# Three-chunk groups and a first transfer that holds the table and the two odd chunks

**Profile.** The page is one execution under the profiler, slowest core; times in us unless marked ns, Lnnn a source line. Parts: engine busy times, 40 slices in busy tenths (PEclk is TensorE's granted clock), DMA queues, the critical chain, the costliest instruction groups (busy, mean ns, idle before and its releaser), DMA issues.

```text
span 73.6 us, 1395 instructions
## 1 busy us (share of the span) xinstructions
PE 53.0 (72%) x515; PEld 11.2 (15%) x515; DVE 39.4 (54%) x81; ACT 29.1 (40%) x35; POOL 5.0 (7%) x14
## 2 busy tenths in 40 slices
PE   0439999667866966786697679669766966879950
PEld 0111111100101010011101001100100110015920
DVE  0004585467448546744854684476458447649920
ACT  6205055145325513531552354155235414526520
POOL 7940000000000000000000000000000000005000
PEclk9999999999999999999999999999999999999999
DMA  1899999999999999999999999999999999970000
GB/s 14 281 408 367 409 405 419 437 432 428 419 419 437 432 423 409 428 428 428 409 432 428 423 409 432 423 423 414 432 419 432 409 432 419 417 303 2 9 0 1
DMA packets 4041, 26.67 MB, mean 362 GB/s; under 512 B 452, under 2 KB 584, under 8 KB 1096
## 3 DMA queue, kind: packets, MB, share of 16 engines
q1 hardware_dynamic: 4040, 26.65, 87.9%
HBM read 26.65 MB, written 0.00 MB: 362 GB/s over the span
## 4 chain that ended last, share of the span: by engine, by line
DMA 72%; DVE 12%; PE 8%; SPq 2%; issue 2%; ACT 0%; DVEq 0%
DMA xw<-groups 72%; DVE sq L211 9%; PE emb L256 3%; PE fin L256 3%; DVE fsq L208 2%; PE h L315 2%; SPq L160 1%; SPq L158 1%; SPq L157 1%; SPq L156 1%; ACT sig L203 0%; PE emb L315 0%; DVEq L225 0%; DVE y L251 0%; PE sums L256 0%
## 5 line engine op out<-in xcount | busy, mean ns | idle before, releaser
L191 ACT ACTIVATE sq<-xw 128x1024 f32<-128x1024 f32 x24 | 25.4, 1060 | 39.1 <-DMA xw<-groups 39.1
L256 PE MATMUL emb<-sq,gz 128*18 128x512 f32 x192 | 26.6, 624 | 15.5 <-DVE gz L231 13.6
L211 DVE TENSOR_TENSOR sq<-xw 128x1024 f32<-128x1024 f32 x24 | 29.2, 1218 | 0.0
L256 PE MATMUL emb<-xw 128*17 128x512 f32 x192 | 26.2, 613 | 0.0
L208 DVE SCALAR_TENSOR_TENSOR fsq<-xw 128x64 f32<-128x64 f32 x24 | 5.4, 226 | 24.7 <-DMA xw<-groups 24.5
L256 PEld LDWEIGHTS emb<-sq,gz 128*18 128x18 f32 x192 | 4.0, 97 | 37.0 <-ACT sq L191 33.3
L256 PEld LDWEIGHTS emb<-xw 128*17 128x17 f32 x192 | 3.7, 98 | 18.1 <-DMA xw<-groups 17.2
L180 POOL TENSOR_TENSOR sqe<-xe 128x512 f32<-128x512 f32 x1 | 1.0, 1039 | 62.5 <-DMA xe<-ends 62.5
L231 DVE TENSOR_REDUCE gz<-fsq 128x4 f32<-128x64 f32 x24 | 5.1, 214 | 0.0
L208 DVE SCALAR_TENSOR_TENSOR fsqe<-par 128x32 f32<-128x32 f32 x1 | 0.2, 194 | 6.3 <-DMA par<-params 6.3
L259 PE MATMUL emb<-ones,pick 32*128 32x512 bf16 x1 | 0.6, 604 | 2.4 <-POOL ones L174 2.4
(11 more groups left out here) (39 smaller groups left out, 12.2 us busy)
## 6 DMA issues: line engine op xcount, KB each, us to landing
xw<-groups SPq DMA_DIRECT2D x23, 1058.0 KB, 8.7
xw<-groups SPq DMA_DIRECT2D x2, 529.0 KB, 4.2
xe<-ends SPq DMA_DIRECT2D x2, 256.0 KB, 9.1
par<-params SPq DMA_DIRECT2D x1, 119.0 KB, 4.6
out<-y SPq DMA_DIRECT2D x1, 2.0 KB
```

Source lines behind the costliest of these rows:

```text
L191: nc.scalar.activation(sq[:, r, a:b], xw[:, r, a:b], ACT.Square).then_inc(act_squared, 1)
L211: nc.vector.tensor_tensor(dst, src, src, ALU.mult).then_inc(dve_squared, 1)
L256: return nc.tensor.matmul(acc, weights, data, start=False, stop=True, skip_group_check=True)
```

**Starting point.**

| what | value |
|---|---|
| time, median of 3 (lowest to highest) | 75.19 us (75.09 to 75.37) |
| the profiled execution: its own time, and its span | 75.39 us, 73.6 us |
| DMA: bytes, packets, mean rate | 26.67 MB, 4041, 362 GB/s |
| transfers: 23 groups; 2 halves; 2 odd chunks; the table | 1058.0 KB; 529.0 KB; 256.0 KB; 119.0 KB |
| busy TensorE, VectorE, ScalarE, GpSimd | 53.0, 39.4, 29.1, 5.0 us |
| shares of the chain: DMA, VectorE, TensorE | 72%, 12%, 8% |
| granted TensorE clock, mean of the span | 1.0 |
| last vector operation on the odd chunks (L242), 128x512 | 0.73 us, from 68.86 us |

**Reference program.**

```python
# input_data: 512 x 12500, factors: 12500 x 16, W1: 128 x 16, W2: 64 x 128, W3: 1 x 64
x_reg = input_data @ W_lin.T + b_lin
emb = input_data @ factors
sum_squared = jnp.square(emb.sum(axis=1))
squared_sum = (jnp.square(input_data) @ jnp.square(factors)).sum(axis=1)
h = jax.nn.relu(emb @ W1.T + b1)
h = jax.nn.relu(h @ W2.T + b2)
dnn_out = h @ W3.T + b3
x = x_reg + 0.5 * (sum_squared - squared_sum)[:, None] + dnn_out
x = 0.5 + jax.nn.sigmoid(x) * 5.0
```

**Patch.** The group has three chunks in place of four, so there are 32 groups in eight laps over the four slots, and a partition's row is 6,348 bytes in place of 8,464. Table, odd chunks and their weights are one first transfer with rows of 5,044 bytes. The odd chunks are squared and multiplied at the start, into the same bank as all others. In a group ScalarE squares two chunks and VectorE one, after its work on the factors. At the end one ReLU of the second layer goes to VectorE.

```diff
-GROUP = TILES
+GROUP = 3
 XW = GROUP * B
 ROW = XW + GROUP * W
-
-FIRST = ROW // 2
 RING = 4
-LAPS = 6
+LAPS = 8
 
 GROUPS = LAPS * RING
 assert GROUPS * GROUP + 2 == CHUNKS
-ENDS = 2
-SQUARES = ((0, XW // 2), (XW // 2, XW))
+HEAD = 2
+
+SHARE = 2 * B
 
 
...
-C_ONE = C_PAIR + TILES
-C_END = C_ONE + 1
-C_ALL = C_END + 2 * W
+C_WHEAD = C_PAIR + TILES
+C_HEAD = C_WHEAD + HEAD * W
+C_ALL = C_HEAD + HEAD * B
...
-        ge = sb("ge", [P, 2])
+        sqh = sb("sqh", [P, HEAD, B])
+        fsqh = sb("fsqh", [P, HEAD, E])
+        gzh = sb("gzh", [P, HEAD, ROWS])
...
+            sp.dma_start(par[:, :], first).then_inc(first_loaded, 16)
             for n in range(GROUPS):
                 if n >= RING:
                     sp.wait_ge(embedded, n - RING + 1)
                     sp.wait_ge(act_squared, n - RING + 2)
                     sp.wait_ge(dve_squared, n - RING + 2)
-                if n == 0:
-                    sp.dma_start(xw[:, 0, 0:FIRST], groups[0, :, 0:FIRST]).then_inc(first_loaded, 16)
-                    sp.dma_start(xw[:, 0, FIRST:ROW], groups[0, :, FIRST:ROW]).then_inc(loaded[0], 16)
-                    sp.dma_start(par[:, :], params).then_inc(par_loaded, 16)
-                else:
-                    sp.dma_start(xw[:, n % RING, :], groups[n]).then_inc(loaded[n % RING], 16)
-            for t in range(ENDS):
-                sp.dma_start(xe[:, t, :], ends[t]).then_inc(end_loaded[t], 16)
+                sp.dma_start(xw[:, n % RING, :], groups[n]).then_inc(loaded[n % RING], 16)
             sp.wait_ge(y_done, 1)
             sp.dma_start(out.rearrange("(q b) -> q b", b=BLOCK), y[::QUAD, :]).then_inc(stored, 16)
             sp.wait_ge(stored, 16)
...
-            nc.gpsimd.memset(sq[:, RING - 1, 0:XW // 2], 0.0).then_inc(act_squared, 1)
-            nc.gpsimd.memset(sq[:, RING - 1, XW // 2:XW], 0.0).then_inc(dve_squared, 1)
+            nc.gpsimd.memset(gzh[:, :, :], 0.0).then_inc(gzh_zeroed, 1)
+            nc.gpsimd.memset(sq[:, RING - 1, 0:SHARE], 0.0).then_inc(act_squared, 1)
+            nc.gpsimd.memset(sq[:, RING - 1, SHARE:XW], 0.0).then_inc(dve_squared, 1)
             nc.gpsimd.memset(gz[:, 0:EARLY, :], 0.0).then_inc(squares_used, EARLY)
             nc.gpsimd.memset(gz[:, EARLY, :], 0.0).then_inc(g_done, 1)
-            pool.wait_ge(end_loaded[1], 16)
-            nc.gpsimd.tensor_tensor(sqe[:, 1, :], xe[:, 1, :], xe[:, 1, :], ALU.mult).then_inc(last_squared, 1)
...
-            a, b = SQUARES[0]
             act.wait_ge(first_loaded, 16)
+            nc.scalar.activation(sqh[:, 0, :], head(0), ACT.Square).then_inc(head_squared, 1)
             with act.Fori(0, LAPS) as lap:
                 for r in range(RING):
                     act.wait_ge(loaded[r], (lap + 1) * 16)
                     act.wait_ge(squares_used, lap * RING + r + 1)
-                    nc.scalar.activation(sq[:, r, a:b], xw[:, r, a:b], ACT.Square).then_inc(act_squared, 1)
-            act.wait_ge(embedded, GROUPS + 2)
+                    nc.scalar.activation(sq[:, r, 0:SHARE], xw[:, r, 0:SHARE], ACT.Square).then_inc(act_squared, 1)
+
+            act.wait_ge(embedded, GROUPS)
             for q in range(TILES):
                 nc.scalar.copy(emb_sb[:, quarter(q)], emb[:, quarter(q)]).then_inc(emb_copied[q], 1)
             for q in (2, 3):
                 act.wait_ge(h1_done, q + 1)
                 nc.scalar.activation(h1_sb[:, quarter(q)], h1[q][:, 0:BLOCK], ACT.Relu).then_inc(h1_relu[q], 1)
-            act.wait_ge(par_loaded, 16)
-            for k in (0, 1):
-                act.wait_ge(h2_done, 2 * k + 2)
-                nc.scalar.activation(h2_sb[:, pair(k)], h2_bank[k][:, 0:BLOCK], ACT.Relu, bias=b2).then_inc(h2_relu, 1)
+            act.wait_ge(h2_done, 4)
+            nc.scalar.activation(h2_sb[:, pair(1)], h2_bank[1][:, 0:BLOCK], ACT.Relu, bias=b2).then_inc(h2_relu, 1)
             act.wait_ge(fin_done, 1)
             nc.scalar.activation(sig[:, :], fin[:, 0:BLOCK], ACT.Sigmoid).then_inc(sig_done, 1)
...
-            def square(dst, src):
-                nc.vector.tensor_tensor(dst, src, src, ALU.mult).then_inc(dve_squared, 1)
-
-            dve.wait_ge(par_loaded, 16)
-            end_factors = par[:, C_END:C_ALL].rearrange("p (c k) -> p c k", k=W)[:, :, 0:E]
-            factor_squares(fsqe[:, :, :], end_factors).then_inc(end_fsq, 1)
-            dve.wait_ge(end_fsq, 1)
-            nc.vector.tensor_reduce(ge[:, :], fsqe[:, :, :], AX_X, ALU.add).then_inc(end_g, 1)
-
             dve.wait_ge(first_loaded, 16)
+            weights = par[:, C_WHEAD:C_HEAD].rearrange("p (c k) -> p c k", k=W)[:, :, 0:E]
+            factor_squares(fsqh[:, :, :], weights).then_inc(head_fsq, 1)
+            nc.vector.tensor_tensor(sqh[:, 1, :], head(1), head(1), ALU.mult).then_inc(head_squared, 1)
+            dve.wait_ge(head_fsq, 1)
+            dve.wait_ge(gzh_zeroed, 1)
+            nc.vector.tensor_reduce(gzh[:, :, W], fsqh[:, :, :], AX_X, ALU.add).then_inc(head_g, 1)
+
             dve.wait_ge(g_done, 1)
-            a, b = SQUARES[1]
             with dve.Fori(0, LAPS) as lap:
                 for r in range(RING):
                     dve.wait_ge(loaded[r], (lap + 1) * 16)
                     dve.wait_ge(squares_used, lap * RING + r + 1)
                     slot = fsq[:, r, :].rearrange("p (c k) -> p c k", k=E)
                     factor_squares(slot, factors(r)).then_inc(fsq_done, 1)
-                    square(sq[:, r, a:b], xw[:, r, a:b])
                     dve.wait_ge(fsq_done, lap * RING + r + 1)
                     sums_at = gz[:, r, :].rearrange("p (c k) -> p c k", k=ROWS)[:, :, W]
                     nc.vector.tensor_reduce(sums_at, slot, AX_X, ALU.add).then_inc(g_done, 1)
-            dve.wait_ge(end_loaded[0], 16)
-            dve.wait_ge(end_g, 1)
-            nc.vector.scalar_tensor_tensor(out=sqe[:, 0, :], in0=xe[:, 0, :], scalar=ge[:, 0:1], in1=xe[:, 0, :],
-                                           op0=ALU.mult, op1=ALU.mult).then_inc(end_squared, 1)
+                    x = xw[:, r, SHARE:XW]
+                    nc.vector.tensor_tensor(sq[:, r, SHARE:XW], x, x, ALU.mult).then_inc(dve_squared, 1)
 
             for q in (0, 1):
                 dve.wait_ge(h1_done, q + 1)
                 nc.vector.tensor_scalar(h1_sb[:, quarter(q)], h1[q][:, 0:BLOCK], 0.0, None, ALU.max).then_inc(h1_relu[q], 1)
-            dve.wait_ge(end_squared, 1)
-            dve.wait_ge(last_squared, 1)
-            nc.vector.scalar_tensor_tensor(out=sqe[:, 2, :], in0=sqe[:, 1, :], scalar=ge[:, 1:2], in1=sqe[:, 0, :],
-                                           op0=ALU.mult, op1=ALU.add).then_inc(ends_added, 1)
 
             dve.wait_ge(sums_done, 1)
             nc.vector.tensor_scalar(line[:, :], sums[:, 0:BLOCK], par[:, C_A:C_A + 1], par[:, C_B:C_B + 1],
                                     ALU.mult, ALU.add).then_inc(line_done, 1)
             dve.wait_ge(line_done, 1)
             nc.vector.tensor_tensor(s2[:, :], sums[:, 0:BLOCK], line[:, :], ALU.mult).then_inc(s2_done, 1)
+            dve.wait_ge(h2_done, 2)
+            nc.vector.tensor_scalar(h2_sb[:, pair(0)], h2_bank[0][:, 0:BLOCK], b2, 0.0, ALU.add, ALU.max).then_inc(h2_relu, 1)
             dve.wait_ge(sig_done, 1)
             nc.vector.tensor_scalar(y[:, :], sig[:, :], 5.0, 0.5, ALU.mult, ALU.add).then_inc(y_done, 1)
...
+
+            pe.wait_ge(first_loaded, 16)
+            for c in range(HEAD):
+                add(emb[QUAD * c:QUAD * c + W, :], par[:, C_WHEAD + c * W:C_WHEAD + (c + 1) * W], head(c))
+            pe.wait_ge(head_squared, 2)
+            pe.wait_ge(head_g, 1)
+            for c in range(HEAD):
+                add(emb[QUAD * (c + 2):QUAD * (c + 2) + ROWS, :], gzh[:, c, :], sqh[:, c, :])
+
             pe.wait_ge(squares_used, EARLY)
-            pe.wait_ge(first_loaded, 16)
...
-            pe.wait_ge(par_loaded, 16)
-            for t in range(ENDS):
-                pe.wait_ge(end_loaded[t], 16)
-                by_quarters(emb, W, par[:, C_END + t * W:C_END + (t + 1) * W], xe[:, t, :]).then_inc(embedded, 1)
 
...
+            pe.wait_ge(g_done, GROUPS + 1)
             pe.wait_ge(act_squared, GROUPS + 1)
-            pe.wait_ge(dve_squared, GROUPS + 1)
-            pe.wait_ge(g_done, GROUPS + 1)
             group_squares(0)
             group_squares(1)
             for q in range(TILES):
@@ -329,10 +306,8 @@
             for q in range(TILES):
                 pe.wait_ge(h1_relu[q], 1)
                 dense(h2_bank[q // 2], q % 2 * H2, C_W2, H2, h1_sb[:, quarter(q)]).then_inc(h2_done, 1)
+            pe.wait_ge(dve_squared, GROUPS + 1)
             group_squares(2)
-            group_squares(3)
-            pe.wait_ge(ends_added, 1)
-            row_product(fin, lambda q: par[:, C_ONE:C_ONE + 1], quarters(sqe[:, 2, :]))
             pe.wait_ge(s2_done, 1)
             row_product(fin, lambda q: par[:, C_PAIR + q:C_PAIR + q + 1], lambda q: s2[:, :])
             pe.wait_ge(h2_relu, 2)
...
+    first = np.zeros((P, C_ALL), np.float32)
```

(69 more changed lines are left out.)

**After the run.** Slower: a run takes 4.3% more time than it did.

| kernel | time, median | lowest to highest |
|---|---|---|
| before, same chip | 75.28 us | 75.09 to 75.40 us |
| after | 78.59 us | 77.93 to 78.97 us |

The change makes the kernel slower: the ratio is 1.043, with a 95% interval of 1.036 to 1.051. The forecast was 75.6 us, and the range ended at 76.3 us. The traces read here are of one execution each: 75.39 us before and, the slowest of its four, 78.97 us after.

A forecast was written before the change was run, and what follows sets the result against it. The prediction took the DMA engines to bound the middle (share 1.01 at 423 GB/s). It summed 75.19 - 0.05 (packets and start) + 0.85 (later dense layer) - 0.4 (given back) = 75.6 us, range 74.9 to 76.3.

The forecast's parts named there:

- The last landing hardly moves: End of the DMA stream: same bytes (26.65 MB) regrouped, so the last landing stays at about 66.9 us.
- TensorE should keep up: Products of each group: one set holds TensorE 0.88 us, so a group costs 1.76 us of the 1.92 between landings.
- Packets, +0.15 us: DMA transfers: shorter rows of 6,348 bytes mean more packets and transfers, put at +0.15 us.
- the start, -0.2 us: Start of the DMA stream: the small table rows leave it, put at -0.2 us.
- The tail, +0.85 - 0.4 us: After the last landing: full group lands last, dense layer later by 0.85 us; vector work, row products, ReLU return about 0.4.
- Slower by over half a per cent: Whole kernel: the outcome of being slower by over 0.5%, given chance 0.44 (within 0.5% 0.34, faster 0.22).
- strongest way to the other side: Start and tail: the start loses less and the tail gives back 0.7 us, ending at 74.8 us; no chance of its own.

**Why the forecast of 75.6 us was wrong.**

**The main cause.** The kernel lost most of its time because the DMA queue held too little near the start. With groups of three chunks (813 KB, 1.94 us each) the ring of four slots holds a quarter less than with four chunks. The odd chunks' products now stand ahead of the first group's, and TensorE runs its first products at half speed. So the first slot was free only at 10.78 us, in place of 8.63 us, with one group left in flight that lasted 2.0 us more (before: three groups, 5.8 us), and the next two landings lost 2.75 us; from 12 to 18 us the DMA moved 268 GB/s instead of 422. Four runs bear it out. Keeping TensorE occupied with products of zeros before its first real ones, in the same order and with the same slots, brought 78.59 us down to 76.48 us. Moving only the odd chunks' products behind the first lap gave 77.61 us, and doubling the slots to eight gave 77.08 us and no hole near the start, with the first refill issued at 9.96 us. With the new first transfer but groups of four chunks, the refill was as late (10.40 us) and harmless: 75.41 us against 75.25 us before.

**"The last landing hardly moves": wrong, and this is the step that failed.** It was put at 66.9 us and came at 69.92 us. The sum counted bytes and rows as if the queue were always full, and never asked whether the refills come in time when a slot holds less and its release comes later. The start of the trace of the kernel before, where products took twice as long until about 9.5 us, was left out of the sum.

**"TensorE should keep up": right in the even stretch, wrong at the start.** A group does cost TensorE 0.86 us twice, of 1.94 us, and three chunks save it nothing. (A set of products was put at 0.88 us, read up to a start that waited for a landing.) But the same rate was assumed for the first five microseconds of products, in which it was half. The delay it caused did not matter as TensorE's time, but as the time of the first refill.

**Packets, +0.15 us, and the start, -0.2 us: small misses.** A group of three lands every 1.944 us where three quarters of the old step (2.562 us) is 1.922 us; over the 28 groups behind the fourth that is 0.6 us, not 0.15 us. The start gained 0.3 us: the fourth group landed at 12.75 us, where the kernel before needed about 13.07 us for as many bytes (its fourth group landed at 14.39 us, with 559 KB more). So -0.3 + 0.6 + 2.75 us gives, to 0.1 us, the 2.99 us by which the last landing moved.

**The tail, +0.85 - 0.4 us: right in size, in part for another reason.** The dense layer starts 1.69 us behind the last landing (forecast 1.7 us; 0.86 us before), and from there to the sigmoid 0.34 us came back. That is +0.5 us. Of the +0.83 us, 0.76 us is the full group that lands last, as forecast: the copies start 1.24 us behind it instead of 0.48 us. The row products of the squares, which were to add the rest, stood ahead of the dense layer before the change too (at 67.36 us; at 71.18 us after). Of what came back, the vector work on the odd chunks shows: the vector operation on the sums (line) starts 0.47 us behind the start of their products, 0.86 us before. TensorE still stood idle 0.34 us for s2, the operation after it; what the fewer row products and the moved ReLU gave was not measured apart.

**The direction.** Slower by over half a per cent was the likeliest case, but for the tail alone; the way by which most was lost was not among the cases, so the right direction was luck for the larger part. The "strongest way to the other side", a start that loses less, did give its 0.3 us and was buried under the loss near the start.

**What stays open.** With three-chunk groups and eight slots the kernel is still 1.8 us above the kernel before. Packets, start and tail explain about 0.8 us, and 0.9 us went in one late landing at 25.3 us, whose refill had been issued more than ten microseconds ahead. Three-chunk groups with the odd chunks last, as before the change, cost 1.8 us (77.09 us) and also had a short hole; there a group whose refill was issued 3.5 us ahead of its turn landed 1.3 us late. With four-chunk groups in only three slots (80.73 us at best), refills issued 3.1 to 3.5 us ahead were at first in time and later, no closer, up to 1.4 us late. More transfers in the queue took the loss near the start away, but how many microseconds are enough does not follow. What makes single transfers late with a well filled queue was not tried; the traces of all five kernels with three-chunk groups have a late landing somewhere, and with four-chunk groups in four slots there is none, so a share of the short rows is not ruled out.

**What to carry to other kernels.**

Before changing the size of a transfer, work out for the first refill of each slot when it is issued and how long what is in flight then lasts; the even stretch says little about it. Work that is moved to the front of an engine's order delays the first release of a slot by its time at the engine's starting speed, which for TensorE was half here. A chain of waits that runs through an engine does not make it the limit: look at the DMA share and at the steps between landings.

**What the runs showed of the hardware.**

**TensorE's start.** Its sets of float32 products of 128x512 started 0.85 us apart up to 10 us and 0.43 us apart after, a factor of two, and this is the step between the clock levels of 1.2 and 2.4 GHz. The rows print a granted clock of 1.00 throughout, but the trace's first clock record, full clock, begins only at 10.05 us, and where nothing is recorded a row prints 1.00 as well. In other traces, too, the first record begins where the products speed up: at 9.44 us before the change, at 8.44 us with eight slots, at 6.66 us with products of zeros first. In the kernel after, where TensorE stood idle for 1.8 us before 5.00 us, the page has both:

```profile
L237 PE MATMUL emb<-xw 128*17 128x512 f32 x192 | 36.5, 603 | 0.8 <-DMA xw<-groups 0.8
...
L237 PE MATMUL emb<-par 128*17 128x512 f32 x4 | 1.9, 1047 | 1.8 <-DMA par<-first 1.8
```

The Trainium skill, page "TensorE: Matmul & The Clock Gate", Part 1, says that the array starts at 1.2 GHz and goes to 2.4 GHz once it has been busy, and warns that recorded clock events are not always reliable. The traces agree with both: with products of zeros from 1.2 us on, the real ones ran at full speed from about 6.9 us, 3 us sooner; and the trace of three-chunk groups alone has no clock record at all, though its products doubled their speed at about 10 us as well.

**Packets slow down when a refill comes late.** In the hole of the kernel after the DMA engines' share stays high while little is moved. Three more refills followed the first (12.49, 14.21 and 15.93 us), so from 10.78 us on there was always one that had been issued and had not landed. Windows:

```profile
12.00:13.00 1.00, 1.00 (x10) 0.34 (x6) 0.18 (x1) 0.19 (x1) 0.00 (x0) 1.00 0.80 127
...
15.00:16.00 1.00, 1.00 (x10) 0.27 (x4) 0.00 (x0) 0.00 (x0) 0.00 (x0) 1.00 0.91 222
```

Packets of 6,348 bytes that otherwise take 0.242 us took up to 1.96 us there. A share near 1 does not say that the DMA moves at its rate; the GB/s beside it do. Why the packets took so long is not shown.

**What one part of a group loses can stay lost.** The sixteen landings of the fourth group lie within 0.6 us (12.10 to 12.71 us); from the seventh group on they lie 1.3 to 1.5 us apart to the end, and a group is whole only with the last. With eight slots it is 0.7 us up to the late landing at 25.24 us and 1.6 us from there on. There, with the DMA engines' share near 1, nothing was made up; with three-chunk groups alone 2.4 us at the late landing went back to 1.3 us, not to less.
